# Stage 1 of a three-stage kernel written out without its loop, with another order of spectra, copies and early loads

### What does this kernel compute?

```python
def autocorrelation(Q, K, V):              # per batch b and channel, L = 512, H = 8
    corr = ifft(fft(q) * conj(fft(k))).real           # along L, k = v = ctx_4096
    w, idx = top_k(corr, 12); w = softmax(w)
    for i in range(12):                               # circular on a clipped index
        out += w[i] * take(v, minimum(idx[i] + pos, L - 1))
    return out
x = x + tanh(g_xattn) * autocorrelation(layernorm(x), ctx_4096, ctx_4096)   # (8, 512, 2048)
x = x + tanh(g_ffn) * (layernorm(x) @ W_base.T + b_base + gated_experts(layernorm(x)))
```

### Which lines change?

Stage 1 loses its loop: all 33 steps are written out, with the same order of engines' work inside a step but for these points. The real half of each spectrum of w is finished (large and small part) before the imaginary half begins. The last output tile of a piece (`h = 0`) is copied out of its two banks in two parts, and the turned weights of the next piece wait for the parts one by one. In the first steps the layernorm scales are turned in the middle of the first spectra of v; GpSimd's second fold of v waits for the first fold of q; statistics and the load of x are reordered; and the eight loads of `b_w` move from before step 0 into steps 4 to 11.

```diff
             def steps(eng, step):
-                for i in range(LOOP[0]):
-                    step(i, i % 2, i % NCH)
-                with eng.Fori(0, (LOOP[1] - LOOP[0]) // TURN) as m:
-                    for u in range(LOOP[0], LOOP[0] + TURN):
-                        step(TURN * m + u, u % 2, u % NCH)
-                for i in range(LOOP[1], STEPS + 1):
+                for i in range(STEPS + 1):
                     step(i, i % 2, i % NCH)
...
+                load_stats(NCH)
                 load_x(1)
                 sp.dma_start(table16[:, :], tables16).then_inc(table16_loaded, 16)
-                load_stats(NCH)
-                load_stats(NCH + 1)
                 b_view = b_rows[:, :].rearrange("p (n e r) -> p n e r", e=E, r=R)
-                for e in range(E):
-                    sp.dma_start(b_view[:, :, e, :], b_w[e].rearrange("(n p) r -> p n r", p=128)).then_inc(b_loaded, 16)
...
                     if i + 2 < STEPS:
                         load_v(i + 2)
                         load_v_last(i + 2)
+                    if i == 0:
+                        load_stats(NCH + 1)
+                        load_x(2)
                     if i + NCH + 2 < STEPS:
                         load_stats(i + NCH + 2)
-                    if i + 2 < STEPS:
+                    if 1 <= i and i + 2 < STEPS:
                         load_x(i + 2)
+                    if NCH <= i < NCH + E:
+                        e = i - NCH
+                        sp.dma_start(b_view[:, :, e, :], b_w[e].rearrange("(n p) r -> p n r", p=128)).then_inc(b_loaded, 16)
...
+                    if n == 0:
+                        turn_scales()          # in v_spectra, after its second v_made; was after v_spectra(0)
...
                 def turn_w(c, four):
-                    for y in range(2):
-                        if least(c) >= 1:
-                            pe.wait_ge(out_kept, 2 * (c - 1) + y + 1)
...
+                    if c >= 1:
+                        pe.wait_ge(out_kept, 2 * c - 1)
...
+                    for j in range(2):
+                        if c >= 1 and j == 0:
+                            pe.wait_ge(cos_kept, c)
+                        elif c >= 1:
+                            pe.wait_ge(out_kept, 2 * c)
...
                                         pe.matmul(pair(to, half)[:, row, :], w_tab[:, h, 2 * half + row, j, :],
                                                   wt16[:, 0, 2 * y + j, :], start=(j == 0 and h == 0), stop=False)
-                        pe.wait_ge(w_lo_made, 2 * c + y + 1)
-                        for half in range(2):
+                            if half == 0:
+                                pe.wait_ge(w_lo_made, 2 * c + y + 1)
                             for row in range(2):
                                 for j in range(2):
                                     mm = pe.matmul(pair(to, half)[:, row, :], w_tab[:, 0, 2 * half + row, j, :],
...
-                    act.wait_ge(out_made, 2 * c + 2 - h)
-                    act.activation(kept[:, h, :, :], pair(four, 1 - h), ACT.Copy, scale=gates[:, 0:1]).then_inc(out_kept, 1)
+                    if h == 1:
+                        act.wait_ge(out_made, 2 * c + 1)
+                        act.activation(kept[:, 1, :, :], pair(four, 0), ACT.Copy, scale=gates[:, 0:1]).then_inc(out_kept, 1)
+                    else:
+                        act.wait_ge(cos_made, c + 1)
+                        act.activation(kept[:, 0, 0, :], pair(four, 1)[:, 0, :], ACT.Copy, scale=gates[:, 0:1])\
+                           .then_inc(cos_kept, 1)
+                        act.wait_ge(out_made, 2 * c + 2)
+                        act.activation(kept[:, 0, 1, :], pair(four, 1)[:, 1, :], ACT.Copy, scale=gates[:, 0:1])\
+                           .then_inc(out_kept, 1)
...
+                deviation(0)
                 copy_v(0, 0, X(0), False)
-                deviation(0)
                 normalise(0)
...
-                    if most(i) + NCH + 1 < STEPS:
+                    if 1 <= i and i + NCH + 1 < STEPS:
                         take_stats(i + NCH + 1, (phase + 1) % NCH)
...
                         keep_out(i - 1, mine, 0)
+                    else:
+                        take_stats(NCH + 1, 1)
...
                 fold_v(0)
                 join_v(0)
+                pool.wait_ge(q_folded, 4)
                 fold_v(1)
...
-                    if most(i) + 1 < STEPS:
+                    if 1 <= i and i + 1 < STEPS:
                         join_v(i + 1)
-                    if most(i) < STEPS:
+                    if i < STEPS:
                         sum_qk(i)
+                    if i == 0:
+                        join_v(1)
```

More of the change, by code:

```diff
@@ L251, in flamingo_kernel @@
             late_added = sem("late_added")
[L253 to L259, removed]
-            def steps(eng, step):
-                for i in range(LOOP[0]):
-                    step(i, i % 2, i % NCH)
-                with eng.Fori(0, (LOOP[1] - LOOP[0]) // TURN) as m:
-                    for u in range(LOOP[0], LOOP[0] + TURN):
-                        step(TURN * m + u, u % 2, u % NCH)
-                for i in range(LOOP[1], STEPS + 1):
+            cos_made, cos_kept = sem("cos_made"), sem("cos_kept")
+            def steps(eng, step):
+                for i in range(STEPS + 1):
                     step(i, i % 2, i % NCH)
@@ L288, in load_v @@
                 def load_v(i):
-                    if least(i) >= 1:
+                    if i >= 1:
                         sp.wait_ge(v_symmed, 2 * i)
@@ L383, in tensor_attention, with turn_scales @@
             def tensor_attention(pe):
+                def turn_scales():
+                    pe.wait_ge(ident_loaded, 16)
+                    pe.wait_ge(order_made, 2)
+                    pe.wait_ge(ln1_step, 6)
+                    for n in range(2):
+                        mm = pe.matmul(bank[7][:, 4 * n:4 * n + 4], order[:, n, :], ln1_rows[:, :, 1 - n::2],
+                                       start=True, stop=True)
+                    mm.then_inc(ln1_turned, 1)
                 def v_spectra(n, at, four):
                     real, imag = pair(four, 0), pair(four, 1)
-                    if least(n) >= 2:
+                    if n >= 2:
                         pe.wait_ge(term_made, 12 * (n - 2) + 10)
@@ L418, in turn_w @@
                 def turn_w(c, four):
-                    for y in range(2):
-                        if least(c) >= 1:
-                            pe.wait_ge(out_kept, 2 * (c - 1) + y + 1)
-                        for ct in range(CT):
[L423 to L429, removed]
+                    if c >= 1:
+                        pe.wait_ge(out_kept, 2 * c - 1)
+                    for ct in range(CT):
+                        pe.wait_ge(w_scaled, 4 * c + ct + 1)
+                        for j in range(2):
+                            mm = pe.transpose(pair(four, 0)[:, j, ct * 128:(ct + 1) * 128],
+                                              corr[:, ct, j * 128:(j + 1) * 128], ident[:, :])
+                    mm.then_inc(w_turned, 1)
+                    for j in range(2):
+                        if c >= 1 and j == 0:
+                            pe.wait_ge(cos_kept, c)
+                        elif c >= 1:
+                            pe.wait_ge(out_kept, 2 * c)
+                        for ct in range(CT):
+                            mm = pe.transpose(pair(four, 1)[:, j, ct * 128:(ct + 1) * 128],
+                                              corr[:, ct, (2 + j) * 128:(3 + j) * 128], ident[:, :])
+                    mm.then_inc(w_turned, 1)
                 def w_spectra(c, mine, other):
@@ L436, in w_spectra @@
                         for half in range(2):
-                            if y == 0 and most(c) + 1 < STEPS:
+                            if y == 0 and c + 1 < STEPS:
                                 pe.wait_ge(q_used, 2 * (c + 1) + half + 1)
@@ L459, in correlate @@
                     for ct in range(CT):
-                        if ct % 2 == 0 and least(i) >= 1:
+                        if ct % 2 == 0 and i >= 1:
                             pe.wait_ge(term_made, 12 * (i - 1) + (4 if ct == 0 else 8))
@@ L470, in out_tiles @@
                 def out_tiles(c, at, four, h):
-                    if most(c) + 1 < STEPS:
+                    if c + 1 < STEPS:
                         pe.wait_ge(corr_split, 2 * (c + 2))
-                    if h == 0 and most(c) == STEPS - 1:
+                    if h == 0 and c == STEPS - 1:
                         pe.wait_ge(late_added, 3)
@@ L484, in out_tiles @@
                         if part == 0:
-                            pe.matmul(to[:, 0, :], last_tab[:, 3, :], v_last[:, at, :], start=False, stop=True)
+                            mm = pe.matmul(to[:, 0, :], last_tab[:, 3, :], v_last[:, at, :], start=False, stop=True)
+                            if h == 0:
+                                mm.then_inc(cos_made, 1)
```

(88 more changed lines are left out.)

16 lines of the change are left out of this document (8 added, 8 removed).

### What did one profiled run look like?

How to read it: one execution, slowest core, us unless ns; L and a number is a source line. 1 busy time by engine, 2 the same in 40 slices (tenths; PEclk the granted TensorE clock), 3 DMA queues, 4 the chain that set the end, 5 groups by cost and what they waited for, 6 DMA issues and landing times.

```text
span 3027.7 us, 37355 instructions
## 1 busy us (share of the span) xinstructions
PE 2836.9 (94%) x12932; PEld 1422.9 (47%) x12932; DVE 1559.0 (51%) x2646; ACT 1081.3 (36%) x1739; POOL 1663.5 (55%) x606
## 2 busy tenths in 40 slices
PE   4699999999999999997799999999999999999999
PEld 2345444444444444443544444444444444444444
DVE  3688989898898889998512122121221212112121
ACT  2556655556655565442422111121211212112120
POOL 3688888988888888884043332424334243342430
PEclk8899999999999999999999999999999999999999
DMA  5554545554555544344755544445444454454541
GB/s 150 111 132 121 128 115 131 130 128 118 126 124 133 128 120 111 93 125 127 277 167 160 160 152 158 147 159 159 152 153 152 156 161 154 152 152 152 160 132 42
DMA packets 276377, 424.72 MB, mean 140 GB/s; under 512 B 168047, under 2 KB 168623, under 8 KB 248885
## 3 DMA queue, kind: packets, MB, share of 16 engines
q1 hardware_dynamic: 257218, 288.98, 36.4%
q10 hardware_dynamic: 19068, 134.73, 13.0%
HBM read 256.79 MB, written 134.32 MB: 129 GB/s over the span
## 4 chain that ended last, share of the span: by engine, by line
PE 57%; DVE 19%; issue 9%; POOL 8%; DMA 3%; ACT 1%; SPq 1%; DVEq 0%; ACTq 0%; POOLq 0%
PE bank L1118 42%; PE bank L482 3%; DVE rows_mem L1316 2%; PE bank L446 2%; DVE top L759 1%; PE bank L414 1%; DVE corr_mem L777 1%; POOL spec_o L897 1%; DVE top L768 1%; DVE term L730 1%; POOL rows_mem L860 1%; POOL rows_mem L861 1%; DVE bank L731 1%; PE bank L1107 1%; PE bank L1108 1%
## 5 line engine op out<-in xcount | busy, mean ns | idle before, releaser
L1309 DVE TENSOR_TENSOR hwt_lo<-bank,hwt_hi 128x128 f16<-128x128 f32 x32 | 9.3, 292 | 1071.5 <-ACT hwt_hi L1199 1071.5
L1341 POOL TENSOR_TENSOR rows_mem<-norm,rows_mem 128x2048 f16<-128x2048 f32 x31 | 126.2, 4070 | 702.8 <-ACT rows_mem L1180 702.8
L1118 PE MATMUL bank<-w_hi,rows_mem 128*128 128x512 f16 x2048 | 489.3, 379 | 3.8 <-DVE rows_mem L1316 3.8
L1118 PE MATMUL bank<-w_hi,parts_mem 128*128 128x512 f16 x2048 | 489.4, 379 | 3.5 <-DVE rows_mem L1316 3.5
L1199 ACT ACTIVATE hwt_hi<-bank 128x128 f16<-128x128 f32 x32 | 8.9, 277 | 930.2 <-PE bank L1126 930.2
L1118 PEld LDWEIGHTS bank<-w_hi,rows_mem 128*128 128x128 f16 x2048 | 200.2, 98 | 251.7 <-DVE rows_mem L1316 13.7
L1118 PEld LDWEIGHTS bank<-w_hi,parts_mem 128*128 128x128 f16 x2048 | 200.4, 98 | 250.9 <-DVE rows_mem L1316 12.8
L897 POOL TENSOR_TENSOR spec_o<-spec_o,term 128x1024 f32<-128x1024 f32 x127 | 296.8, 2360 | 32.9 <-DVE term L713 30.0
L465 PE MATMUL bank<-table,prods 128*128 128x256 f32 x1024 | 236.3, 384 | 38.2 <-DVE spec_o L719 33.6
L1118 PE MATMUL bank<-w_lo,rows_mem 128*128 128x512 f16 x1024 | 262.8, 379 | 0.0
L1118 PE MATMUL bank<-w_lo,parts_mem 128*128 128x512 f16 x1024 | 262.8, 379 | 0.0
(11 more groups left out here) (199 smaller groups left out, 5178.8 us busy)
## 6 DMA issues: line engine op xcount, KB each, us to landing
parts_behind<-parts_mem SPq DMA_DIRECT2D x256, 128.0 KB
parts_ahead<-parts_mem SPq DMA_DIRECT2D x128, 256.0 KB
rows_mem<-x_scratch SPq DMA_DIRECT2D x32, 1024.0 KB, 4.8
rows_mem<-parts_behind ACTq DMA_DIRECT2D x32, 1024.0 KB, 6.1
out_dram<-rows_mem SPq DMA_DIRECT2D x32, 1024.0 KB, 3.9
norm<-in_x_dram ACTq DMA_DIRECT2D x31, 1024.0 KB, 5.6
x_scratch<-norm ACTq DMA_DIRECT2D x31, 1024.0 KB, 4.9
rows_mem<-parts_ahead ACTq DMA_DIRECT2D x30, 1024.0 KB, 5.9
```

Of the source, the lines that this page charges most:

```text
L1118: mm = pe.matmul(dense[o][:, :], nt(par, part)[:, k, :], w[:, k, o * 512:(o + 1) * 512], start=(k == 0 and n == 0), stop=False)
L1341: pool.tensor_tensor(norm_lo, norm[:, :], norm_hi, ALU.subtract).then_inc(norm_lo_made, 1)
```

### What were the times without the change?

| | |
|---|---|
| time, median of three runs | 3023.3 us |
| time of the profiled execution | 3029.54 us |
| span of the profile | 3027.7 us |
| granted TensorE clock, mean | 0.984 of full speed |
| busy TensorE / VectorE / ScalarE / GpSimd, whole span | 94% / 51% / 36% / 55% |
| busy TensorE, VectorE, GpSimd from 500 to 700 us (stage 1) | 189.31, 182.53, 163.91 of 200 us |
| busy TensorE, VectorE, GpSimd from 0 to 100 us | 38.73, 38.90, 32.40 of 100 us |

### What happened to the run time?

The kernel now needs 1.6% less time.

The changed kernel took 2977.97 us (median of four runs, 2973.59 to 2978.79) against 3025.28 us for the kernel before in the same session: 47.3 us less, a ratio of 0.984 with a 95% interval of 0.9823 to 0.9857. The span of the profiled execution fell from 3027.7 to 2977.0 us.

The account below looks back on a forecast made before the run. Only stage 1 (1.43 ms of 3.02) was to change, with a second cycle through GpSimd binding about 0.1 us later. Gains of 24 + 15 + 5 + 1 + 2 = 47 us off 3023.3 gave about 2976 us, range 2960 to 2995.

Parts of the forecast that it names:

- The start: First steps of stage 1: reordered statistics and loads, earlier scales and first fold save 24 us of 33.7 us of VectorE waits.
- The loop: Stage 1 loop: five turns each holding VectorE about 3.2 us, 16.0 in all, go when written out; 15 us counted.
- The fear that straight instructions would arrive late: 24 former loop steps: late written-out instructions cost some 3 us each, 72 in all, ending about 3048 us; chance 0.02 slower.
- The steps after a statistics step: Stage 1 steps in which TensorE catches up after a statistics step: 5 us gained, counted with the loop.
- The plain steps: Stage 1 spectra of w: most of VectorE's 39.9 us wait goes, but GpSimd's cycle binds about 0.1 us later; 1 us for all.
- The split copy and the last piece: Output tile copied in two parts, and the last piece of stage 1: 2 us gained.
- the 3 us for the spectra, the copy and the last piece: Stage 1: 1 us for finishing the real half of w's spectra first, plus 2 for the split copy and last piece.

### Why was the prediction right, and which of its terms were off?

**The main cause.** Predicted were 2976 us, and 2977.97 us were measured, 47.3 us below the kernel before. The 47 us come from stage 1 alone, and they are three things. The new order of the first steps, put into the old kernel alone, took off 21.8 us. The loop written out alone took off 17.5 us, 13.7 of them in the 24 looped steps. The order of the spectra with the split copy took off about 12 us: with those undone in the changed kernel the ratio to the kernel before rose from 0.984 to 0.9879. The three add up to 51 us instead of 47; each is uncertain by 5 us or more, so nothing can be read from the difference.

**The start, predicted at 24 us.** Measured 21.8 us alone and 23.8 us by the start of step 2 in the changed kernel. The step was: two waits of VectorE, 26.1 and 7.6 us, end because statistics, small loads and x no longer stand in each other's way, and part of the 33.7 us remains. That was right, and the runs show why the waits do not add up one by one. Moving only the weight loads gave 4.7 us: it cut the second wait to 0.9 us and left the first as it was. Moving only the second statistics gave 3.8 us, although it brought the first split 14.2 us forward: the next step then took 54.5 instead of 45.8 us, as GpSimd's folds started late behind the weight loads. Together, and with scales and the first fold of q earlier, they gave more than twice their sum. In the changed kernel the first fold of q, on VectorE, took 4.8 instead of 10.0 us, and the first split then waits for a table: TensorE idles 10.2 us for it. Which share of the start belongs to the earlier scales and which to the load order was not tried one by one.

**The loop, predicted at 15 us from VectorE's 3.2 us at each turn.** Measured were 13.7 us in the looped steps and 17.5 us in all, with the loop alone written out. The size was right, the place only in part. The five steps in which the loop turns back were 1.1 to 1.3 us longer than in straight code, 5.8 us together, and not 3.2 us each: VectorE's waits for TensorE's real half grew from 39.9 to 47.6 us, and those for ScalarE's copy from 13.4 to 16.5 us, once the turns were gone. The other 7.9 us lie in the other looped steps; statistics steps took 43.2 us in the loop and 42.8 us in straight code. One sign there is a wait of VectorE of up to 0.2 us between two of its own instructions, 18 times and 4.0 us in all, that the waits of the straight kernel do not show; what else made these steps longer is open. The fear that straight instructions would arrive late fell: four written-out steps took 164.7 to 165.9 us where the loop had been, against 164.7 us for four steps behind the loop that had always been straight.

The wait at each turn had stood in the trace of the kernel before as "issue", with nothing in the program to wait for:

```profile
320.92 1.23 DVE L680 TENSOR_TENSOR prods<-bank,spec_v 128x1024 f32<-128x1024 f32 x1 [3.23 <-issue]
```

From 318 to 322 us the DMA moved two packets and no others, both of an instruction queue, and the same holds around the other four such waits (from 485 to 489, for one). From 140 to 1180 us the same queue moved 41 packets in the kernel before and 39 with the loop written out, there without such a wait. The Trainium skill, "Runtime: NRT & Kernel Launch", section "Instruction fetch mechanics", says that a taken branch out of the fetched window makes the engine fetch the target before it goes on, while straight code is prefetched; the trace fits this, with 3.2 us a turn, an instruction load beside each, and no such wait in the straight steps. That the load is what VectorE waited for is not shown by a record.

**The steps after a statistics step, predicted at 5 us and booked with the loop.** In one step of four the layernorm statistics of the next batch are finished, and the step behind it was to win as TensorE catches up. This was the term that was mis-placed and mis-sized. With the loop written out alone the seven steps still took 41.1 to 42.0 us (41.1 to 43.4 before; the 4.0 us that six of them lost are part of the 13.7). Only with the order of the spectra changed did they fall to 40.4 to 40.7 us. With the old order VectorE waited 2.13 us in them for TensorE's real half and GpSimd's sum came early enough, so the earlier real half pays: the wait fell to 0.49 us, and the seven steps took 8.8 us less.

**The plain steps, predicted to gain 0.1 us although VectorE's wait of 39.9 us would go.** Right: 40.4 us with either order of the spectra. Two cycles of almost the same length stood side by side, and the change shortened one. The other runs from the end of VectorE's selection (the largest twelve and their weights) through ten operations of GpSimd (23.6 us) to a product of VectorE, and from there through the correlation's split and the selection back (16.8 us). The wait of VectorE for TensorE fell to 10.3 us, and the wait for GpSimd rose from 15.4 to 42.0 us in its place. That this cycle set the pace is shown by cutting it: with GpSimd's sum two operations earlier, and nothing else changed, the step fell to 38.95 us and the kernel to 2927.59 us, 50 to 53 us more, as much as the whole change had brought.

**The split copy and the last piece, predicted at 2 us.** In the traces, between the changed kernel and the one with both undone, the new order and copy brought 1.9 us in the last step and about 2.4 us behind it (1404.71 against 1389.59 us at the first small part of stage 2, less the 12.7 us up to the last split), and 1.9 us in step 1. The split copy was not tried by itself; in step 1 it has nothing to do yet, and the wait for the real half is shorter by the same 1.9 us.

That the total was right to 2 us is in part luck, because the errors cancel: the loop's 20 us (15, and 5 for the steps after statistics) were 6 us more than the looped steps gave, the start's term was 2 us too high, and the 3 us for the spectra, the copy and the last piece were some 9 us too low.

### What carries over to other kernels?

When a wait of 1.5 us in every step is about to go, look for the second cycle: follow each producer of the next instruction back one step and compare the end times. Here the other operand was ready 0.2 us before the engine came for it, and that margin, not the wait, was the most that a plain step could gain; it gained less than 0.05 us (40.4 us before and after). In a start-up phase, waits seen one behind another are not a list of savings, since with one removed the next step may wait for the other; and an engine at 95% busy is not proved to be the pace until something else has been moved.

### What did the runs show of the hardware?

VectorE and GpSimd slowed each other in the first fold of q. Timeline of the kernel before, both engines at work on operands in SBUF:

```profile
45.62 3.20 POOL L877 TENSOR_TENSOR v_odd<-rows_mem 128x1024 f32<-128x1024 f32 x1
46.55 3.35 DVE L861 TENSOR_TENSOR rows_mem<-rows_mem 128x1024 f32<-128x1024 f32 x1
48.90 3.20 POOL L879 TENSOR_TENSOR rows_mem<-rows_mem 128x1024 f32<-128x1024 f32 x1
49.94 3.25 DVE L863 TENSOR_TENSOR parts_mem<-rows_mem 128x1024 f32<-128x1024 f32 x1
```

And of the changed kernel, where GpSimd's second fold of v waits for this one to end:

```profile
41.14 1.22 DVE L874 TENSOR_TENSOR rows_mem<-rows_mem 128x1024 f32<-128x1024 f32 x1
...
42.39 1.23 DVE L876 TENSOR_TENSOR parts_mem<-rows_mem 128x1024 f32<-128x1024 f32 x1
```

The same instruction took 3.35 us beside GpSimd and 1.22 us alone, and the fold 10.0 us (44.27 to 54.32) against 4.8 us (40.00 to 44.76). VectorE's products with an operand in PSUM took 1.22 us while GpSimd worked. The Trainium skill, "SBUF — State Buffer", section "Who interferes with whom", says that a VectorE instruction with two inputs in SBUF contends with a GpSimd instruction that reads SBUF, for one pair of ports under an exclusive lock, so that one of them blocks fully. The trace agrees, since the records end in turn: VectorE's of 46.55 us ends at 49.90, 1.08 us after GpSimd's of 45.62 has ended (48.82), GpSimd's of 48.90 ends at 52.10, 2.20 us after that, and VectorE's of 49.94 ends at 53.19, 1.09 us later. Alone one took 1.22 us and the other 2.35 us, so each seems to do nearly all of its work after the other's end.
